# A new opening block with loads in the order of need, scratch tensors in contiguous rows, later cell outputs, and first exponents after four heads' maxima

**Profile.** How to read it: one execution, slowest core, us unless ns; L and a number is a source line. 1 busy time by engine, 2 the same in 40 slices (tenths; PEclk the granted TensorE clock), 3 DMA queues, 4 the chain that set the end, 5 groups by cost and what they waited for, 6 DMA issues and landing times. The chain is left out here.

```text
span 725.6 us, 14423 instructions; the slowest of 8 cores (723.3 to 725.6 us)
## 1 busy us (share of the span) xinstructions
PE 622.0 (86%) x5125; PEld 383.3 (53%) x5125; DVE 465.0 (64%) x1366; ACT 392.5 (54%) x1003; POOL 139.6 (19%) x197
## 2 busy tenths in 40 slices
PE   3669899999998789999973799999999974996996
PEld 2434455555554467666651255555555533663875
DVE  2558778879783477777775877787777707564122
ACT  2322667667677366666650066666666651782431
POOL 1220100101011166666650001010000004400000
PEclk9765899999999899999985589999999995996998
DMA  4397739168484600000002022713900007000000
GB/s 103 105 152 169 127 97 155 39 132 181 112 135 95 99 2 1 1 2 1 1 1 68 5 63 60 141 13 87 141 12 1 3 1 229 4 1 1 1 1 11
DMA packets 32166, 46.36 MB, mean 64 GB/s; under 512 B 11726, under 2 KB 19030, under 8 KB 32096
## 3 DMA queue, kind: packets, MB, share of 16 engines
q1 hardware_dynamic: 31808, 45.45, 30.8%
q10 hardware_dynamic: 288, 0.00, 0.0%
HBM read 34.74 MB, written 10.31 MB: 62 GB/s over the span
## 5 line engine op out<-in xcount | busy, mean ns | idle before, releaser
L849 ACT ACTIVATE x_probs<-x_exp_ps 128x400 f32<-128x400 f32 (+1 forms) x384 | 184.0, 506 | 99.0 <-PE x_exp_ps L720 92.5
L694 PE MATMUL x_max_ps<-x_k_st,x_q_st 96*100 96x512 bf16 (+1 forms) x384 | 158.7, 425 | 20.5 <-DMA x_q_st<-x_q_dram 11.3
L900 DVE CUSTOM_DVE_ANT_0 x_piece_masked<-x_max_ps,x_mask_q 100x512 bf16<-100x512 f32 (+1 forms) x192 | 118.8, 656 | 38.7 <-PE x_max_ps L694 35.3
L720 PE MATMUL x_exp_ps<-x_q_st,x_k_st 102*128 102x200 bf16 (+1 forms) x768 | 131.1, 254 | 7.4 <-ACT x_probs L849 5.4
L903 DVE TENSOR_REDUCE x_max_parts<-x_max_ps 100x1 f32<-100x512 f32 (+1 forms) x192 | 115.8, 652 | 33.2 <-PE x_max_ps L694 30.8
L720 PEld LDWEIGHTS x_exp_ps<-x_q_st,x_k_st 102*128 102x128 bf16 (+1 forms) x768 | 70.5, 101 | 65.9 <-ACT x_probs L849 22.3
L694 PEld LDWEIGHTS x_max_ps<-x_k_st,x_q_st 96*100 96x100 bf16 x384 | 49.9, 130 | 75.8 <-issue 28.1
L734 PE MATMUL x_o_ps<-x_probs,x_v 128*18 128x200 f32 x1536 | 84.6, 338 | 1.5 <-ACT x_probs L849 1.5
L716 PE MATMUL x_exp_ps<-x_mask_k,ident_bf 128*128 128x400 bf16 x192 | 65.5, 341 | 3.7 <-ACT x_probs L849 3.7
L613 POOL TENSOR_TENSOR x_k_parts<-x_k_rest,x_k_parts 128x512 bf16<-128x512 f32 (+1 forms) x24 | 26.8, 1122 | 151.7 <-ACT x_k_parts L834 151.7
L840 ACT ACTIVATE x_q_st<-x_misc,row_side 6x400 bf16<-6x400 f32 x32 | 17.1, 579 | 62.7 <-PE x_misc L702 62.7
(11 more groups left out here) (254 smaller groups left out, 984.0 us busy)
## 6 DMA issues: line engine op xcount, KB each, us to landing
x_k_dram<-x_k_parts SPq DMA_DIRECT2D x24, 361.0 KB
x_k_st<-x_k_dram SPq DMA_DIRECT2D x7, 1083.0 KB, 12.1
x_ctx_raw<-in_ctx SPq DMA_DIRECT2D x8, 704.0 KB
x_k_st<-x_k_dram SPq DMA_DIRECT2D x7, 722.0 KB, 15.8
x_k_st<-x_k_dram SPq DMA_DIRECT2D x9, 361.0 KB, 17.0
x_q_st<-x_q_dram SPq DMA_DIRECT2D x48, 50.0 KB, 2.2
moe_w<-in_L_ffn_w SPq DMA_DIRECT2D x1, 2048.0 KB, 11.0
x_q_dram<-x_q_par SPq DMA_DIRECT2D x8, 150.0 KB, 2.1
```

The source lines that it names most:

```text
L694: nc.tensor.matmul(max_ps[i % 3][0:S, 0:w], q_st[r][0:SPLIT, h // 2, (h % 2) * S:(h % 2) * S + S], k_st[r][0:SPLIT, h // 2, c0:c0 + w], st ...
L720: mm = nc.tensor.matmul(out[:, t * 2 * S:(t + 1) * 2 * S], k_st[r][0:FOLD, pair0 + t, ch * P:ch * P + k], q_st[r][0:FOLD, pair0 + t, :], s ...
L849: nc.scalar.activation(probs[i % (2 * GROUP)][0:k, :], exp_ps[i % 2][0:k, 0:4 * S], ACT.Exp, scale=SCALE).then_inc(xs.exp_out, 1)
L900: nc.vector.tensor_tensor_reduce(piece_masked[:, i % 2, 0:w], piece, mask_q[:, c0:c0 + w], 1.0, LEAST, ALU.add, ALU.max, max_parts[:, h, j ...
```

**Timings so far.**

| what | before |
| --- | --- |
| time, median of 3 runs | 729.25 us (728.99 to 730.02) |
| profiled execution: its own time | 727.11 us |
| span of its slowest core | 725.6 us (723.3 to 725.6 on the eight cores) |
| busy share of that span | TensorE 86%, VectorE 64%, ScalarE 54%, GpSimd 19% |

**Computes.**

```python
def reference(x, ctx_1024, mask_SxS2_bk0, g_xattn, g_ffn, ...):
    def _L0_xattn_ref(x1, x2, wq, wk, wv, wo, bo):        # 16 heads of 8; _L1_xattn_ref has the same form, with the mask
        q = (x1 @ wq.T).reshape(b, n, HEADS, HEAD_DIM).transpose(0, 2, 1, 3)
        k = (x2 @ wk.T).reshape(b, m, HEADS, HEAD_DIM).transpose(0, 2, 1, 3)
        v = (x2 @ wv.T).reshape(b, m, HEADS, HEAD_DIM).transpose(0, 2, 1, 3)
        dots = jnp.einsum('bhnd,bhmd->bhnm', q, k) * SCALE
        attn = jax.nn.softmax(dots, axis=-1)
        out = jnp.einsum('bhnm,bhmd->bhnd', attn, v)
        return out.transpose(0, 2, 1, 3).reshape(b, n, DIM) @ wo.T + bo
    ...
    def _L0_ffn_ref(inputs, ...):                          # a cell of 6 nodes, each with an attention of 8 heads
        for c in range(NUM_NOD):
            ...
            o = _mha(q, k, v, Wq[c], Wk[c], Wv[c], Wo[c])
            nodes[c] = act_w[c] * o + q
        return _layernorm(nodes[NUM_NOD - 1], ln_g, ln_b)
    ...                                                    # _L1_ffn_ref: attention of 16 heads, then 2 of 8 experts for each token
    x = x + jnp.tanh(g_xattn[0]) * _L0_xattn_ref(_layernorm(x, axis=-1), ctx_1024, ...)
    x = x + jnp.tanh(g_ffn[0]) * _L0_ffn_ref(_layernorm(x, axis=-1), ...)
    x = x + jnp.tanh(g_xattn[1]) * _L1_xattn_ref(_layernorm(x, axis=-1), ctx_1024, ctx_1024, mask_SxS2_bk0, ...)
    x = x + jnp.tanh(g_ffn[1]) * _L1_ffn_ref(_layernorm(x, axis=-1), ...)
    return x
```

**Modification.** The setup block goes; its work moves into the first cross-attention block, with a semaphore for each group of weights (the key weights first, the last four at the end) and the tokens loaded from ScalarE's queue. Each waits only for what it reads; the scaled bias is needed by a GpSimd addition only. The order of the preparation is new, and the second sequence's nine pieces move behind the first one's, into the slots before the first exponents. The scratch tensors are laid out part by part with the eight head pairs of a row side by side: a row is read back in one piece (broadcast to the three, two or one places where a key part stands), and each key part of the first sequence is read when it has been written. In each layer the first exponents need the maxima of heads 0 to 3 only: the first sequence's slots 0 to 11 take head pairs 0 and 1, slots 12 to 23 pairs 2 and 3, 15 maxima pieces are ahead at the first slot, and two are issued a slot until the old lead is reached. In the cell block a unit's outputs are issued one slot later, right behind the scores, and the copy of the outputs stands behind the early takes of its slot. A wait for two token tiles is added ahead of a GpSimd spread in the last block.

```diff
-def setup(nc, ctx, A, sh, xs):
...
-            @block.sync
-            def _(sp):
-                xs.load_ctx(sp, A, 0)
-                for n, name in enumerate(names):
-                    sp.dma_start(raw[:, n, :], A[name]).then_inc(sem["first_loaded" if n < 4 else "loaded"], 16)
-                sp.dma_start(sh.x[:, :, :], A["x"].rearrange("b s d -> s b d")).then_inc(sem["x_loaded"], 16)
-                xs.spread_ones(sp)
-
...
+class First:
...
+    IDENT, HEAD16, ALTERNATE, MADE = 3, 6, 8, 13
+    GROUPS = ((1, 2), (0, 1), (2, 4), (4, 8))
...
+    def load_weights(self, eng, A, k):
+        for i in range(*self.GROUPS[k]):
+            eng.dma_start(self.raw[:, i, :], A[self.names[i]]).then_inc(self.w_in[k], 16)
+
+    def load_tokens(self, eng, A):
+        eng.dma_start(self.sh.x[:, :, :], A["x"].rearrange("b s d -> s b d")).then_inc(self.x_in, 16)
+
+    def load_gates(self, eng, A):
+        for n, name in enumerate(("g_xattn", "g_ffn")):
+            eng.dma_start(self.g[:, 2 * n:2 * n + 2], A[name].partition_broadcast(P)).then_inc(self.g_in, 16)
+
...
+    def turn_weights(self, nc, pe, k, banks):
+        first, end = self.GROUPS[k]
+        pe.wait_ge(self.w_in[k], 16 * (end - first))
+        out = self.place_of(k, banks)
+        for i in range(first, end):
+            mm = nc.tensor.transpose(out[:, i - first, :], self.raw[:, i, :], self.sh.ident[:, :])
+        mm.then_inc(self.w_mm, 1)
+
+    def copy_weights(self, nc, act, k, banks):
+        act.wait_ge(self.w_mm, k + 1)
+        nc.scalar.copy(self.sh.cross_w[:, self.GROUPS[k][0]:self.GROUPS[k][1], :], self.place_of(k, banks)).then_inc(self.w_out, 1)
...
+PRODUCTS = ((0, 0), (1, 0), (2, 0), (0, 1), (1, 1), (0, 2))
 RUNS = ((0, 3), (3, 2), (5, 1))
+WHOLE_K = (0, 1, 2)
...
-        self.k_dram = [nc.dram_tensor(f"x_k_dram{r}", [PAIRS, 3, PAIR, SK], BF16).ap() for r in range(3)]
-        self.q_dram = [nc.dram_tensor(f"x_q_dram{r}", [D, 3, 2 * S], BF16).ap() for r in range(3)]
+        self.k_dram = [nc.dram_tensor(f"x_k_dram{r}", [3, PAIR, PAIRS, SK], BF16).ap() for r in range(3)]
+        self.q_dram = [nc.dram_tensor(f"x_q_dram{r}", [3, PAIR, PAIRS, 2 * S], BF16).ap() for r in range(3)]
...
-    def write_k(self, sp, n, k_parts, parts=(0, 1, 2)):
+    def write_k(self, sp, n, k_parts, parts=WHOLE_K):
 
         made = ((self.prep_out, n * 9 + 6), (self.mid_out, n * 3 + 3), (self.low_out, n * 3 + 3))
         for part in parts:
             sp.wait_ge(*made[part])
-            sp.dma_start(self.k_dram[n % 3][:, part, :, :], k_parts[:, part, :]).then_inc(self.k_written[n % 3], 16)
-
-    def read_k(self, sp, n, pairs, landed):
-
-        for first, length in RUNS:
-            sp.dma_start(self.k_st[n % 3][PAIR * first:PAIR * (first + length), pairs, :],
-                         self.k_dram[n % 3][pairs, 0:length, :, :].rearrange("p a r n -> (a r) p n")).then_inc(landed, 16)
+            sp.dma_start(self.k_dram[n % 3][part].rearrange("r p n -> p r n"), k_parts[:, part, :]).then_inc(self.k_written[n % 3][part], 16)
+
+    def await_k_written(self, eng, n, parts=WHOLE_K):
+        for part in parts:
+            eng.wait_ge(self.k_written[n % 3][part], (n // 3 + 1) * 16)
+
+    def read_k(self, sp, n, pairs, landed, parts=WHOLE_K):
+
+        for part in parts:
+            first, times = RUNS[part]
+            width = (pairs.stop - pairs.start) * SK
+            sp.dma_start(self.k_st[n % 3][PAIR * first:PAIR * (first + times), pairs, :],
+                         self.k_dram[n % 3][part, :, pairs, :].rearrange("r p n -> r (p n)").unsqueeze(0).to_broadcast(
+                             [times, PAIR, width])).then_inc(landed, 16)
 
...
     def write_q(self, sp, n):
         sp.wait_ge(self.q_out, n + 1)
-        sp.dma_start(self.q_dram[n % 3], self.q_par[:, :, :, :].rearrange("d a t q -> d a (t q)")).then_inc(self.q_written[n % 3], 16)
+        for part in range(3):
+            sp.dma_start(self.q_dram[n % 3][part].rearrange("r p n -> p r n"),
+                         self.q_par[:, part, :, :].rearrange("d t q -> d (t q)")).then_inc(self.q_written[n % 3], 16)
+
+    def await_q_written(self, eng, n):
+        eng.wait_ge(self.q_written[n % 3], (n // 3 + 1) * 16 * 3)
 
     def read_q(self, sp, n):
         r = n % 3
         after(sp, self.exp_mm, (n - 2) * 4 * CH)
-        sp.wait_ge(self.q_written[r], (n // 3 + 1) * 16)
-        for j, (part, _) in enumerate(PRODUCTS):
-            sp.dma_start(self.q_st[r][PAIR * j:PAIR * j + PAIR, :, :],
-                         self.q_dram[r][:, part, :].rearrange("(p r) n -> r p n", r=PAIR)).then_inc(self.q_in[r], 16)
+        self.await_q_written(sp, n)
+        for first, parts in RUNS:
+            sp.dma_start(self.q_st[r][PAIR * first:PAIR * (first + parts), :, :],
+                         self.q_dram[r][0:parts, :, :, :].rearrange("a r p n -> (a r) (p n)")).then_inc(self.q_in[r], 16)
 
...
     LEAD = 6
+    AHEAD = 15
...
         order = [] if masked else [("xn", lo), ("q", lo)]
-        order += [("xn", lo + 1), ("q", lo + 1), ("place", lo, 0)]
+        order += [("xn", lo + 1), ("q", lo + 1), ("place", lo, 0), ("place", lo, 2)]
...
         def maxima_at(b, s):
 
+            def issued(t):
+                return max(0, min(AHEAD + t + 1 + max(0, t + 1), t + 1 + LEAD + MAXES // 2))
+
             t = (b - lo) * SLOTS + s
-            if t < -LEAD:
-                of_half = MAXES // 2
-                pieces = [k for k in range(of_half) if k * (HALF - LEAD) // of_half == t + HALF]
-            else:
-                pieces = [t + LEAD + MAXES // 2]
-            return [(lo + k // MAXES, k % MAXES) for k in pieces if k < B * MAXES]
+            return [(lo + k // MAXES, k % MAXES) for k in range(issued(t - 1), issued(t)) if k < B * MAXES]
+
+        placed = {-1: (lo, 0), 8: (lo, 2), PLACE: (lo, PAIRS // 2)}
+        split = {-4: (lo, 0), 5: (lo, 2), SPLIT_SLOT: (lo, PAIRS // 2)}
+        for n in range(lo + 1, hi):
+            start = (n - lo) * SLOTS
+            placed.update({start + PLACE - HALF: (n, 0), start + PLACE: (n, PAIRS // 2)})
+            split.update({start + SPLIT_SLOT - HALF: (n, 0), start + SPLIT_SLOT: (n, PAIRS // 2)})
 
+        def pairs_from(n, p0):
+
+            return 2 if n == lo and p0 < PAIRS // 2 else PAIRS // 2
+
...
-        def of_slot(i):
+        def of_slot(n, i):
 
             f, s = i // HALF, i % HALF
+            if n == lo and f == 0:
+                return f, s % CH, 2 * (s // CH)
             return f, s // 2, 4 * f + 2 * (s % 2)
+
...
                 def stack_first_k():
 
-                    xs.write_k(sp, 0, k_parts, (0, 1))
+                    halves = slice(0, PAIRS // 2), slice(PAIRS // 2, PAIRS)
+                    xs.write_k(sp, 0, k_parts, (0,))
                     xs.write_q(sp, 0)
+                    xs.write_k(sp, 0, k_parts, (1,))
+                    xs.await_k_written(sp, 0, (0,))
+                    xs.read_k(sp, 0, halves[0], xs.half_in, (0,))
                     xs.write_k(sp, 0, k_parts, (2,))
                     xs.read_q(sp, 0)
-                    sp.wait_ge(xs.k_written[0], WRITES)
-                    xs.read_k(sp, 0, slice(0, PAIRS // 2), xs.half_in)
-                    xs.read_k(sp, 0, slice(PAIRS // 2, PAIRS), xs.k_in[0])
+                    for part in (1, 2):
+                        xs.await_k_written(sp, 0, (part,))
+                        xs.read_k(sp, 0, halves[0], xs.half_in, (part,))
+                    xs.read_k(sp, 0, halves[1], xs.k_in[0])
 
                 if layer == 0:
+                    first.load_weights(sp, A, 0)
+                    xs.load_ctx(sp, A, 0)
+                    first.load_weights(sp, A, 2)
+                    first.load_weights(sp, A, 3)
...
                         after(pe, xs.o_out, n)
-                    for i in range(GROUP * w, GROUP * (w + 1), 2):
-                        f, ch, pair0 = of_slot(i)
-                        for tile in range(4):
-                            pair, t = pair0 + tile, tile % 2
+                    for i in range(GROUP * w, GROUP * (w + 1)):
+                        f, ch, pair0 = of_slot(n, i)
+                        for t in range(2):
+                            pair, tile = pair0 + t, (pair0 + t) % 4
                             mm = nc.tensor.matmul(o_ps[32 * tile:32 * tile + 2 * (XD + 1), f * 2 * S:(f + 1) * 2 * S],
                                                   v[n % 3][:, ch, 2 * pair:2 * pair + 2, :].rearrange("k h d -> k (h d)"),
-                                                  probs[(i + tile // 2) % (2 * GROUP)][:, t * 2 * S:(t + 1) * 2 * S],
+                                                  probs[i % (2 * GROUP)][:, t * 2 * S:(t + 1) * 2 * S],
                                                   start=(ch == 0 and f == 0), stop=(ch == CH - 1), skip_group_check=True)
                     mm.then_inc(xs.pv_mm, 1)
...
                 if layer == 1:
                     pe.wait_ge(once, ONCE)
                 if layer == 0:
```

(180 more changed lines are left out.)

163 lines of the change are left out of this document (52 added, 111 removed).

**Predicted.** The prediction saw limits in the opening's bias and key traffic, VectorE's maxima without idle time, and TensorE's cell waits. It summed 729.25 - 17.5 (opening) - 0.5 (four heads) - 8 (cell) = 703 us, range 694 to 714.

**Outcome.** The edit cost 17.6% of the run time.

The changed kernel took 857.9 us (median of four runs) against 729.63 us for the kernel before, measured beside it: a ratio of 1.1757, 95% interval 1.173 to 1.1784. It is 128 us slower. In some executions the cores of a die show a lower granted clock and take some per cent longer; the ratios, and the times of the experiments, leave these out. The profiled execution had a span of 855.7 us on its slowest core, core 3 again; its eight cores took 846.0 to 855.7 us.

The account below looks back on a forecast made before the run.

Parts of the forecast that it names:

- The key reads: Opening: writing and reading key parts one by one lets two thirds of the traffic run ahead of the first maximum.
- the forecast 19: Opening: with the scaled bias off the path, the low key part is done near 19 us, 11 us sooner.
- The 12 us themselves: Opening: from low key part to first maximum 12 us instead of 18.8, so the maximum at about 31 us.
- The opening: Start to first maximum: bias off the path and part-by-part key traffic, a gain of 17.5 us.
- Four heads first: Attention: twelve fewer maxima bring first exponents 7 us forward, nearly all given back; 0.5 us for both layers.
- the value products: Attention, first 24 slots: two column blocks, not four, cost TensorE part of a us a group, mostly beneath VectorE.
- The cell: Cell block: outputs a slot later end TensorE's 23 waits, 10.5 us, for copied transposed weights; 8 us counted.
- The way to slower: Second sequence's keys, long pieces to one partition, delay maxima 20 us; value products 10 more: 733 us; slower 0.04.

**Why the prediction was wrong.**

The main cause of the loss is the outermost dimension of the stacked key reads. With copies outermost they ran on about as few DMA engines as there were copies: 3.0 to 1.0 of sixteen were busy during such a read and TensorE's wait for it, and a sequence's 2.2 MB took 45 us instead of 12 to 17. Five times TensorE ran out of keys, 108.7 us of waits, and once, at the end of the first attention block, it stood 12.9 us for a key write issued behind such a read. Turning two dimensions of those reads, with the same bytes and pieces, took the changed kernel from 857.9 to 719.20 us; giving the old kernel only the new layout and reads took it from 730.59 to 874.75 us. By the Trainium skill's page "DMA: Bandwidth & Descriptors", section "Rules for kernel authors", an outermost dimension of a size c below 16, "e.g. a leading zero-stride broadcast of c copies", confines the whole DMA to at most c engines; the traces agree: with only one key part read copies outermost, 2.6 engines were busy (a share of 0.16) at three copies and 2.1 (0.13) at two. By its section "Why a DMA increments its semaphore by 16 and not by 1" they are, for a queue like this one, the lowest-numbered ones, which would put the transfer of two copies on two of the other's three engines. No run here shows an engine's number, but from 158 to 163 us, some 8 us after both had been issued, three engines were busy (0.19) and not five, and both together took 45 us where one alone took 31 or 35.

Point by point:

- **The key reads.** The prediction looked at the part-by-part reads for the first sequence only: with two thirds of the traffic run ahead, the first maximum was to come 12 us behind the low key part. The reads of the later sequences had no term in its sum. This is the step that failed. The low part was done at 20.2 us, near the forecast 19, but the first maximum came at 54.2 us, 34 us later, and a later sequence's read took 45 us, about three times as long as before, which cost the 108.7 us of waits.
- **The 12 us themselves.** Even with the rows outermost, the first maximum came at 40.6 us on core 3, some 20 us behind the low part, where it had been 18.8 us. Two things lie in that tail: the low part's write was issued 6.0 us after the part was done (1.7 before), since the queue first waited for the high part's write to read it back; and from 30 to 45 us the DMA engines were 86% busy. The opening gave 8.4 to 10.1 us, not 17.5 (by the prediction's own 19 and 12 us it would be 18.0).
- **Four heads first.** The prediction gave it 0.5 us: earlier exponents, all given back. With the rows outermost, the step cost 10.8 us in the median (719.20 against 708.41 us with eight heads) and 8.0 us on core 3. The prediction saw that the value products would have two column blocks for four, but hid them beneath VectorE. They took 1.53 us a group for 0.88, 9.3 us more of TensorE's busy time in all, and VectorE waited for TensorE in its turn, 2.79 us behind one group that took 2.86 us at a low clock.
- **The cell.** Issuing a unit's outputs a slot later was to take away TensorE's wait for the copied transposed weights. The mechanism was right and the size low: that wait, 10.5 us in the block, is gone, and the scores take 111.6 us for 122.9, 11.3 us less where 8 were forecast.
- **The way to slower.** The prediction named late keys as the strongest way, but for the second sequence only, at 733 us, and from long pieces into one partition. The pieces were innocent: of the same length, they landed in 11.0 to 16.5 us once the rows were outermost.

Without the slow reads and the four heads, the opening, the contiguous rows and the cell outputs together took 708.41 us, 21.2 us below the kernel before; the prediction's terms for them were 25.5.

**What to carry to other kernels.**

Before a transfer's access pattern is changed, look at the size of its outermost dimension as well as at its bytes and pieces: here the broadcast belonged behind the 16 rows. When TensorE waits for a DMA, read the DMA share of that very stretch: here it was 0.94 to 0.98 with the rows outermost, and 0.06 to 0.19, one to three sixteenths, where the transfer itself was narrow. And an estimate for a changed transfer has to be made for every place that uses it, not only for the one that the change is about.

**What the runs showed of the hardware.**

A narrow read holds up what is issued behind it. A key write issued 18 us after such a read was waited for 29.6 us, against 6.9 us in the kernel before and 6.5 us with the rows outermost; by this wait the end of the first attention block came some 12 us later. The load of the cell's query weights, issued at 218.74 us behind a key read, kept the issuing queue for 42.35 us, until the keys had landed; in the kernel before the same issue took 17.33 us, and what the longer hold cost is not shown. That write and load stood behind the narrow read on the few engines it used is argued from the times only.

The engines of a narrow read did not all move the same: 14 to 18 GB/s each with three at work, some 25 with two or one. Why is open.

The granted clock can stay at its lower level through 30 us of busy TensorE. With the rows outermost and four heads first, core 0 and core 2 ran the same last block (busy us by stretch, the clock behind them; core 0, then core 2):

```profile
600.00:615.00 15.00, 13.97 (x105) 9.34 (x104) 8.10 (x22) 10.97 (x40) 10.88 (x23) 0.88 0.43 113
615.00:630.00 15.00, 14.89 (x133) 10.12 (x130) 7.95 (x31) 12.31 (x44) 0.00 (x0) 1.00 0.01 2
```
```profile
600.00:615.00 15.00, 14.95 (x73) 8.86 (x72) 5.52 (x18) 7.64 (x27) 9.52 (x20) 0.50 0.21 60
615.00:630.00 15.00, 15.00 (x73) 9.52 (x72) 3.75 (x14) 7.49 (x27) 0.00 (x0) 0.50 0.00 1
```

Core 2 stayed at 0.50, 1.2 GHz, in both stretches, did 146 matmuls where core 0 did 238, and ended at 722.4 us against 709.0. Both had come out of a stretch with few matmuls (33 and 34 from 585 to 600 us, at a mean clock of 0.55 and 0.52); what kept one of them down is not known.
